# A transformer block with a mixture of experts as one program: slots reordered, and two stages joined

### What does this kernel compute?

```python
# 16 sequences x 512 tokens x 128 features, fp32
# 1. per sequence: three layer norms, a masked linear layer, attention with 16 heads of 8, an MLP of 512
out = layernorm(x, g1, b1) @ (sf_w * mask).T + sf_b;          x1 = x + out
out = attention(layernorm(x1, g2, b2))   # relu(scores) * causal, divided by its row sum, @ v, @ wo.T + bo
x2  = x1 + out
out = relu(layernorm(x2, g3, b3) @ ff1.T + ff1_b) @ ff2.T + ff2_b
x   = layernorm(x + x2 + out)            # 8192 tokens
# 2. mixture of 32 experts, 4 per token, within the best 4 of 8 groups; at most 1280 tokens per expert
scores = softmax(x @ wg.T);  w, idx = top4(scores masked by group);  w = w / (w.sum() + 1e-9)
y[token] += w * ((silu(xe @ w1[e]) * (xe @ w3[e])) @ w2[e])   # for each expert e, on its list of tokens xe
z = (silu(x @ sw1) * (x @ sw3)) @ sw2                         # shared expert
x = layernorm(x + y + z)
```

### What does the change do?

The two blocks become one, so that each engine goes on from its last piece of the sequence stage to its first of the expert stage with explicit waits (TensorE waits for the last readers of its PSUM banks). Buffers are laid out so that those of both stages share one block; the six tiles of the final result now lie on XE, SH and HT. Weights of the first four experts are loaded as soon as the last context product is done. The 16 indirect DMAs of a sequence go out by choice instead of by tile, the choice with the lowest expert number first (k = 3 is the lowest, since the slot numbers are sorted in descending order), and for the last sequence each choice has a semaphore of its own: expert 0's list is loaded when only k = 3 has been sent, expert 1's when k = 2 has too, and so on. Within the slots, VectorE issues the context products and the reciprocals first and the denominators last, the third norm and the sums of weights earlier; SyncE issues the stack copies ahead of the stores of x2 and xT; most routing works sit one slot earlier, and a few works of TensorE and ScalarE sit one slot later or earlier.

```diff
-PE_AT = {... "v": 0, "pv": (5, 6, 7, 7), "by_token": 9, "ct": 27, "wo": 28, "t3": 35, "ff1": (36, 37, 38, 38), "ff2": (41, 42, 43, 44), "t4": 53, "logits": 54, "counts": 66}
-ACT_AT = {... "q_part2": -8, "k_part2": -5, "save": 7, "ctT": 27, "n3T": 35, "h1": (36, 37, 38, 38), "x2T": 53, "exp": 57}
-DVE_AT = {... "v_out": 0, "den": 9, "rden": 10, "ctx": 11, "xm": 28, "stats2": 29, "aggr2": 30, "norm2": 33, ... "group_four": 57, "group_mark": 58, "group_left": 59, "masked": 60, "top": 61, "top_four": 62, "top_mark": 63, "sel": 64, "weight_sum": 65, "row": 66, "pos": 66, ...}
-POOL_AT = {... "x1b": -8, "xfb": -8, "q_less2": -7, "k_less2": -4, ...}
+PE_AT = {... "v": 1, "pv": (5, 6, 7, 7), "by_token": 9, "ct": 28, "wo": 29, "t3": 35, "ff1": (36, 37, 38, 39), "ff2": (41, 42, 43, 44), "t4": 52, "logits": 54, "counts": 66}
+ACT_AT = {... "q_part2": -6, "k_part2": -6, "save": 7, "ctT": 28, "n3T": 35, "h1": (36, 37, 38, 39), "x2T": 52, "exp": 60}
+DVE_AT = {... "v_out": 1, "den": 9, "rden": 10, "ctx": 11, "xm": 29, "stats2": 30, "aggr2": 31, "norm2": 33, ... "group_four": 56, "group_mark": 57, "group_left": 58, "masked": 59, "top": 60, "top_four": 61, "top_mark": 62, "sel": 63, "weight_sum": 64, "row": 65, "pos": 66, ...}
+POOL_AT = {... "x1b": -10, "xfb": -8, "q_less2": -7, "k_less2": -5, ...}
...
+        last_sent = [sem(f"last_sent{i}") for i in range(TOPK)]
...
+            sp.wait_ge(pv_done, 4 * NB)
+            for e in range(DEEP):
+                weights(e)
             for i in range(2):
-                sp.wait_ge(rows_sent[i], SENT * NB // 2)
                 sp.wait_ge(x2_stored[i], 16 * NB // 2)
             sp.wait_ge(xT_saved, 16 * NB)
+            sp.wait_ge(rows_sent[0], SENT * (NB // 2))
+            sp.wait_ge(rows_sent[1], SENT * (NB // 2 - 1))
             for e in range(NE):
                 after(sp, out_saved, (e - DEEP) * PER + 3)
+                if e < TOPK:
+                    sp.wait_ge(last_sent[TOPK - 1 - e], 16 * TILES)
                 sp.dma_start(LIST[q][:, :, :], slots_v[e]).then_inc(list_in[q], 16)
...
-                tile, k = divmod(at, TOPK)
+                k, tile = TOPK - 1 - at // TILES, at % TILES
+                sent = last_sent[k] if f.n == NB - 1 else rows_sent[f.par]
...
-                        after(pool, xs_ready, c.n - 1)
+                        after(pool, xm_ready, c.n - 1)
                         nc.gpsimd.tensor_tensor(X1B[c.par][:, :, :], X1[:, :, :], row_bc(BO), ALU.add)
...
                     last, owed = None, False
+                    for step, name in ((1, "rden"), (2, "ctx")):
+                        for hg in range(4):
+                            if q := due(b, s, DVE_AT[name] + 5 * hg):
+                                owed, last = owed or last is not None, context(q, hg, step)
...
-                    for step, name in enumerate(("den", "rden", "ctx")):
-                        for hg in range(4):
-                            if q := due(b, s, DVE_AT[name] + 5 * hg):
-                                owed, last = owed or last is not None, context(q, hg, step)
...
                         for t in range(TILES):
-                            nc.vector.max(GM8[:, t, :], GM[:, t, :])
+                            last_max = nc.vector.max(GM8[:, t, :], GM[:, t, :])
+                        last_max.then_inc(dve_slots, 1)
+                        ticks[0] += 1
...
                     if e := due(b, s, DVE_AT["group_four"]):
+                        after(dve, dve_slots, ticks[0])
                         last = nc.vector.memset(GM8[:, :, TOPG:8], OUT_OF_REACH)
...
+                    for hg in range(4):
+                        if q := due(b, s, DVE_AT["den"] + 5 * hg):
+                            owed, last = owed or last is not None, context(q, hg, 0)
...
+            pe.wait_ge(pos_ready, NB)
+            pe.wait_ge(lg_ready, NB)
+            pe.wait_ge(x2T_ready, NB)
+            pe.wait_ge(xf_ready, NB)
+            pe.wait_ge(o_saved, 4 * NB)
             transpose(0)
...
-        moe_scope.close()
```

More of the change, by code:

```diff
@@ L156, in build @@
         TICK, WARM = sb("TICK", [P, 1]), sb("WARM", [P, TILES])
+        ROWS = pair("ROWS", [P, TILES, ROW])
+        X2T = sb("X2T", [P, SEQ])
+        LG, ML = sb("LG", [P, TILES, NE]), sb("ML", [P, TILES, NE])
+        GM, GM8 = sb("GM", [P, TILES, GROUPS]), sb("GM8", [P, TILES, 8])
+        GR, KG = sb("GR", [P, TILES, GROUPS]), sb("KG", [P, TILES, GROUPS])
+        RMAX, NRMAX = sb("RMAX", [P, TILES]), sb("NRMAX", [P, TILES])
+        M8 = sb("M8", [P, TILES, 8])
+        MR = sb("MR", [P, TILES, NE])
+        SEL = sb("SEL", [P, TILES + 1, NE], BF16)
+        EXWM, ZW = sb("EXWM", [P, 2, TILES, NE]), sb("ZW", [P, 2, TILES])
+        EX, WM = EXWM[:, 0, :, :], EXWM[:, 1, :, :]
+        PB = sb("PB", [P, TILES, NE])
+        CARRY = sb("CARRY", [P, NE])
+        D8 = sb("D8", [P, TILES, 8])
+        IDX = pair("IDX", [P, TILES, TOPK], I32)
         seq_scope = ExitStack()
         place = seq_scope
+        ATT = pair("ATT", [P, 4, TILES * SEQ])
+        QS, KS = pair("QS", [P, NH2, SEQ], BF16), pair("KS", [P, NH2, SEQ], BF16)
         X, X1B, XFB = pair("X", [P, TILES, D]), pair("X1B", [P, TILES, D]), pair("XFB", [P, TILES, D])
@@ L272, in build, with ring @@
         SENT = 16 * TILES * TOPK
-        seq_block = seq_scope.enter_context(nc.Block())
-        @seq_block.sync
+        seq_scope.close()
+        place = ctx
+        DEEP, YDEEP = 4, 6
+        def ring(name, shape, dt=FP32, n=DEEP):
+            return [sb(f"{name}_{i}", shape, dt) for i in range(n)]
+        W1, W2, W3 = ring("W1", [P, D]), ring("W2", [P, D]), ring("W3", [P, D])
+        LIST, OUTB = ring("LIST", [P, CT, ROW]), ring("OUTB", [P, CT, D])
+        TAKEN, RANK, IDS = ring("TAKEN", [P, CT, NE], FP32, 2), ring("RANK", [P, CT], FP32, 2), ring("IDS", [P, CT], I32)
@@ new lines, in build @@
+        RSUM, WT = ring("RSUM", [P, CT], FP32, 2), ring("WT", [P, CT])
+        XE, SH, HT = pair("XE", [P, SEQ]), pair("SH", [P, SEQ]), pair("HT", [P, SEQ])
+        XSH, X2B = pair("XSH", [P, SEQ]), pair("X2B", [P, TILES, D])
+        ZX = sb("ZX", [P, NB, TILES, D])
+        YA, YB = sb("YA", [P, NB, TILES, D]), sb("YB", [P, NB, TILES, D])
+        RES = [tile[:, :].rearrange("p (t d) -> p t d", t=TILES) for tile in (*XE, *SH, *HT)]
+        SUMS = 8
+        FSTATS, FMV = ring("FSTATS", [P, TILES, 6], FP32, SUMS), ring("FMV", [P, TILES, 2], FP32, SUMS)
@@ new lines, in build @@
+        FVE, FRSTD, FSHIFT = (ring(n, [P, TILES], FP32, SUMS) for n in ("FVE", "FRSTD", "FSHIFT"))
+        list_in = [sem(f"list_in{i}") for i in range(DEEP)]
+        shared_in = [sem("shared_in0"), sem("shared_in1")]
+        scattered = [sem(f"scattered{i}") for i in range(DEEP)]
+        (tr_done, xe_ready, h_done, silu_done, ht_ready, ffn_done, out_saved, taken_ready, rank_ready, ids_ready) = (
+            sem(n) for n in ("tr_done", "xe_ready", "h_done", "silu_done", "ht_ready", "ffn_done", "out_saved",
+                             "taken_ready", "rank_ready", "ids_ready"))
@@ new lines, in build @@
+        rsum_ready, wt_ready = sem("rsum_ready"), sem("wt_ready")
+        ya_in, yb_in = [sem(f"ya_in{i}") for i in range(4)], [sem(f"yb_in{i}") for i in range(4)]
+        last_in = [sem(f"last_in{i}") for i in range(NB // 2)]
+        out_stored = [sem(f"out_stored{i}") for i in range(YDEEP)]
+        (plane_laid, zx_added, near_added, far_added, total_done, fstats_done, faggr_done, feps_added, frstd_ready,
+         shift_ready, res_ready) = (sem(n) for n in (
+            "plane_laid", "zx_added", "near_added", "far_added", "total_done", "fstats_done", "faggr_done",
+            "feps_added", "frstd_ready", "shift_ready", "res_ready"))
@@ new lines, in build @@
+        BY_PE, BY_DVE = range(4), range(4, 12)
+        SHARED = -1
+        CHUNKS = []
+        for e in range(NE):
+            CHUNKS += [(e, 0, 4), (e, 4, 4), (e, 8, 2), (SHARED, 2 * (e % 2), 2)]
+        PER = len(CHUNKS) // NE
+        NCH = len(CHUNKS)
+        OWN = [k for k, ch in enumerate(CHUNKS) if ch[0] != SHARED]
+        LISTED, SCATTERED = 16 * 4, 16 * CT
+        T_BANK, H1_BANK = [SC[:, 0, :], SC[:, 1, :]], [SC[:, 2, :], SC[:, 3, :]]
+        H3_BANK, OUT_BANK = [LA[:, :], LB[:, :]], [LC[:, :], O[:, :]]
@@ L277, in _ @@
+        SUM_BANK = [*T_BANK, *H1_BANK, *H3_BANK, *OUT_BANK]
+        block = ctx.enter_context(nc.Block())
+        @block.sync
         def _(sp):
@@ new lines, in _, with weights @@
+            run_sequences(iteration)
+            sp.wait_ge(pv_done, 4 * NB)
+            def weights(e):
+                for dst, src in ((W1, w1), (W3, w3), (W2, w2)):
+                    sp.dma_start(dst[e % DEEP][:, :], src[e]).then_inc(list_in[e % DEEP], 16)
+            for e in range(DEEP):
+                weights(e)
+            for i in range(2):
+                sp.wait_ge(x2_stored[i], 16 * NB // 2)
+            sp.wait_ge(xT_saved, 16 * NB)
+            sp.wait_ge(rows_sent[0], SENT * (NB // 2))
```

(223 more changed lines are left out.)

204 lines of the change are left out of this document (10 added, 194 removed).

### What did one profiled run look like?

The page is one execution under the profiler, slowest core; times in us unless marked ns, Lnnn a source line. Parts: engine busy times, 40 slices in busy tenths (PEclk is TensorE's granted clock), DMA queues, the critical chain, the costliest instruction groups (busy, mean ns, idle before and its releaser), DMA issues. The chain is left out here.

```text
span 1260.7 us, 23505 instructions
## 1 busy us (share of the span) xinstructions
PE 1014.9 (81%) x7800; PEld 588.4 (47%) x7800; DVE 715.0 (57%) x2733; ACT 503.0 (40%) x820; POOL 787.7 (62%) x888
## 2 busy tenths in 40 slices
PE   2668888788888888888888750499988988898696
PEld 1324454354445444544454440366756665565342
DVE  5545776676677667777776541155534433443376
ACT  1345554544554455545555310133332322232007
POOL 3213336746866685668666567377777777777757
PEclk9989999999999999999999965699998998899799
DMA  2566757824543444245424121657564455443596
GB/s 74 162 175 186 216 155 205 211 88 128 149 136 92 130 146 125 85 138 151 133 74 145 60 75 65 189 167 210 159 200 134 135 175 170 141 135 102 185 343 228
DMA packets 220004, 188.43 MB, mean 149 GB/s; under 512 B 19952, under 2 KB 194160, under 8 KB 219888
## 3 DMA queue, kind: packets, MB, share of 16 engines
q1 hardware_dynamic: 120560, 101.11, 26.9%
q10 hardware_dynamic: 76800, 43.59, 12.4%
q0 software_dynamic: 22528, 42.24, 10.2%
HBM read 63.59 MB, written 98.11 MB: 128 GB/s over the span
## 5 line engine op out<-in xcount | busy, mean ns | idle before, releaser
L1114 POOL DMA_INDIRECT y<-OUTB,IDS x320 | 306.5, 958 | 116.4 <-issue 95.1
L369 POOL DMA_INDIRECT slots<-ROWS,IDX x256 | 252.9, 988 | 78.7 <-issue 78.7
L903 PE MATMUL O<-ATT,VONE 128*9 128x512 f32 (+3 forms) x2048 | 179.3, 446 | 19.3 <-ACT ATT L719 18.5
L494 DVE SCALAR_TENSOR_TENSOR ATT<-SC,CAUSAL 128x512 f32<-128x512 f32 x256 | 164.4, 684 | 52.6 <-PE SC L871 45.3
L716 ACT ACTIVATE ATT<-SC 128x1024 f32<-128x1024 f32 x128 | 131.1, 1024 | 130.6 <-PE SC L871 129.9
L871 PE MATMUL SC<-QS,KS 64*128 64x128 bf16 (+1 forms) x2048 | 128.7, 237 | 35.0 <-DMA KS<-KP 28.5
L350 POOL TENSOR_TENSOR VE<-MV,EPS 128x4 f32<-128x4 f32 x64 | 12.9, 202 | 226.8 <-DVE MV L471 226.5
L1151 ACT ACTIVATE SH<-SC 128x256 f32<-128x256 f32 (+1 forms) x128 | 62.8, 490 | 206.5 <-PE LA L1271 121.9
L871 PEld LDWEIGHTS SC<-QS,KS 64*128 64x128 bf16 x2048 | 59.1, 95 | 131.4 <-issue 62.5
L1279 PEld LDWEIGHTS LC<-W,HT 128*128 128x128 f32 x384 | 57.7, 211 | 70.1 <-DVE HT L1206 46.6
L1270 PE MATMUL SC<-XE,W 128*128 128x512 f32 (+1 forms) x192 | 89.1, 548 | 0.0
(11 more groups left out here) (214 smaller groups left out, 1891.3 us busy)
## 6 DMA issues: line engine op xcount, KB each, us to landing
LIST<-slots SPq DMA_DIRECT2D x32, 810.0 KB
slots<-FILL ACTq DMA_DIRECT2D x64, 324.0 KB, 4.2
y<-FILL ACTq DMA_DIRECT2D x32, 512.0 KB, 3.8
QS<-QP SPq DMA_DIRECT2D x96, 128.0 KB
KS<-KP SPq DMA_DIRECT2D x96, 128.0 KB
YA<-y SPq DMA_DIRECT2D x8, 1024.0 KB, 10.5
W<-in_w_dram SPq DMA_DIRECT2D x96, 64.0 KB
slots<-FILL ACTq DMA_DIRECT2D x32, 162.0 KB
```

The source lines that it names most:

```text
L369: pool.indirect_dma_start(out=slots[:, :], out_offset=bass.IndirectOffsetOnAxis(ap=IDX[f.par][:, tile, k:k + 1], axis=0), in_=ROWS[f.par][ ...
L494: last = nc.vector.scalar_tensor_tensor(out=att_diagonal(hg, side, h), in0=SC[:, 2 * (s % 2) + side, :].rearrange("p (k q) -> p k q", k=TI ...
L903: last = nc.tensor.matmul(O[32 * i:32 * i + DH + 1, key * P:SEQ], VONE[b.par][:, key, 4 * hg + i, :], att, start=key == 0, stop=key == 2)
L1114: pool.indirect_dma_start(out=y4[:, :], out_offset=bass.IndirectOffsetOnAxis(ap=IDS[q][:, tile:tile + 1], axis=0), in_=OUTB[q][:, tile, :] ...
```

### What were the times without the change?

| | |
|---|---|
| median of 3 runs | 1265.23 us (1262.98 to 1267.93) |
| the profiled execution's own time / its span | 1263.56 us / 1260.7 us |
| busy: PE, DVE, ACT, POOL | 81%, 57%, 40%, 62% of the span |
| mean granted TensorE clock | 0.937 |
| indirect DMAs, sequence stage (L369) | 256, 252.9 us busy, 988 ns each |
| indirect DMAs, expert stage (L1114) | 320, 306.5 us busy, 958 ns each |

### What happened to the run time?

Run time went down by 1.0%.

| | before | after |
|---|---|---|
| median | 1267.93 us (1262.98 to 1269.68, 7 runs) | 1257.22 us (1242.15 to 1258.49, 7 runs) |
| ratio after / before | | 0.9897, 95% interval 0.9855 to 0.9939 |
| profiled execution's own time / span | 1263.56 / 1260.7 us | 1258.49 / 1256.2 us |
| busy: PE, DVE, ACT, POOL | 81%, 57%, 40%, 62% | 82%, 61%, 40%, 63% |
| mean granted TensorE clock | 0.937 | 0.921 |

The change is faster by 1.0%, 10.7 us by the medians, where 23 us had been forecast. The two profiled executions are less far apart, 5.1 us, as that of before lies near the fastest of its kernel's runs and that of after is the slowest of its seven. The seam did what was forecast. This is the timeline of after at the seam (start, duration, engine, line, operation, idle before); it answers to the earlier trace rows.

The account below looks back on a forecast made before the run. GpSimd's scatters were taken to pace the expert stage, so the end moves with the first of them. From 1265 us, 15 at the seam and 8 in the sequences were subtracted, giving 1242 us, range 1224 to 1254.

Parts of the forecast that it names:

- The seam: Between sequence and expert stage: GpSimd's idle time falls from 19.2 to about 4 us, 15 us saved, up to 19.
- What bounds it: Expert stage: GpSimd's 320 scatters take about 404 us whatever other engines do; the end moves with its first expert scatter.
- The sequences, 8 us saved: Sequence stage: denominators last and the third norm earlier give back waits, 0.5 us for each of 16 sequences, 8 us.
- The way to the other side: Sequence stage: works a slot later and late denominators make TensorE wait 1.5 us more per sequence, 24 us, giving 1274.

### Why was the prediction wrong?

The prediction was 1242 us, with a range of 1224 to 1254; 1257.22 us was measured.

**The main cause.** The seam saved what was forecast, 17.6 us, but the new order of works within the slots made the sequence stage end 10.6 us later: from the first of the 16 sequences to the last it took 654.0 us instead of 636.5. The cost is TensorE's clock. In the changed kernel it falls to the lower level about once per sequence (granted clock 0.92 instead of 1.00 over three whole sequences), so that the same matmuls take 39.4 us per sequence instead of 36.9, while TensorE's idle time stays at 5.0 to 5.2 us. With two useless matmuls put into the 2.0 us in which TensorE waits once per sequence for VectorE's third norm, the changed kernel took 1226.5 us instead of 1257.2. What makes this wait is that the third norm, moved to the front of its slot, starts with three works of GpSimd on 128x512 elements: 3.92 us instead of 2.0 to 2.4. With that norm alone put back, the kernel took 1227.4 us.

**What bounds it: right.** The forecast said that GpSimd's scatters pace the expert stage, 404 us at 1.26 us each, and that the end moves with the first of them. It came 7.0 us earlier (808.48 for 815.47 us), and the last one 6.9 (1211.31 for 1218.24 us).

**The seam, 15 us: right, a little low.** GpSimd's idle time fell from 19.17 to 1.54 us, 17.6 us. The forecast counted 3.12 us from the end of the last sequence's fourth row DMA to the load of the first expert's list; it took 1.4; that no end of a block lies between them any more is the likely reason. From the load to the first result it allowed 16.05 us at most, which took 15.3. With the seam alone the kernel took 1248.2 us, against 1265.0 for the kernel before beside it.

**The sequences, 8 us saved: this step failed.** The forecast counted "0.5 us for each of 16 sequences" from VectorE's 28.9 us of waits at the denominators and TensorE's 7.7 us at the third norm. The first wait did fall, to 6.5 us; the second rose to 14.1. What was missed is that the length of the norm isn't fixed: it depends on what GpSimd does at the time, and moving the norm earlier moved it into GpSimd's run. With GpSimd's four 128x512 works of a sequence replaced by ones on 128x4 elements, the norm in its new place took 1.12 us and TensorE's wait for it was gone. Nor did the sum have a term for the clock. The gain of the order itself was real: with the two useless matmuls in the gap a sequence took 41.6 us, 0.5 less than the 42.1 before, as forecast, and with the norm put back 41.2. The clock took 2.8 us and left a loss of 2.3 in each of the last eight sequences. The rest of the reordering was worth more than the 8 us forecast: the seam alone took 1248.2 us, and the changed kernel with only the norm put back 1227.4.

**The way to the other side.** It named the works moved a slot later and the late denominators, 1.5 us of waiting more per sequence, 24 us in all. The size of the loss, 17.5 us, came near by luck, as it came by another way: with all of those works left where the change puts them and only the norm moved back, there was no loss, and TensorE waits no more in the changed kernel than before.

**How the parts add up in the profiles.** VectorE writes the values (VONE) once per sequence. The first is written 0.7 us later than before; fifteen sequences cost 17.5 us; from the last VONE to the first expert scatter it is 113.2 us instead of 138.4, 25.2 less. Of these 17.6 are the seam, and about 2 come from VONE being written a slot later; the other 5 or so lie in the draining of the last sequences. With the seam alone, tables and order as before, this stretch was 20.9 us shorter than before, 17.9 of them GpSimd's idle time, so 3 of the 5 come without the reordering; the rest wasn't tested. Together 0.7 + 17.5 - 25.2 = -7.0 us.

**The range** rested on a loss by waiting and left out that the clock is a second state that a small wait can switch. The seven runs of the changed kernel go with it: mean granted clocks of 0.921 to 0.924 go with 1255.8 to 1258.5 us, 0.929 with 1249.7 and 0.937 with 1242.15, the time that was forecast.

### What carries over to other kernels?

Before a work of VectorE is moved, look at what GpSimd does at that moment, and compare the lengths of the same instruction in different places (one of the norm's four took 0.34 and 1.20 us here): a work that comes sooner but meets GpSimd's tiles can end later, and delays all that stand behind it. Count TensorE's busy time per iteration, not only its waits: when idle time stays and busy time grows with the same matmuls, look at the granted clock. Here it was worth 2.8 us of a sequence's 44.4 to fill one wait of 2.0 us with useless matmuls, and 3.1 us to put the norm back, which shortened that wait by only 0.4. When two changes come together, time each alone; here joining the stages gave 17 us by itself, and the moved norm lost 30 of the 38 us that the whole would have won without it.

### What did the runs show of the hardware?

VectorE's tensor_scalar on 128x128 fp32, of which its third norm (NORM_D) has four, took 0.34 us alone, and 1.20 us in the median beside GpSimd's works of 128x512, each about the length of one of these (1.26 us). This is the view of NORM_D's instructions in 436 to 604 us (duration in ns: smallest, median, largest), in the changed kernel and in the one in which GpSimd works on 128x4 elements:

```profile
L605 DVE TENSOR_SCALAR NORM_D<-XM,MV,RSTD x16: 334/1195/1440, 454.0 to 590.7; 128x128 f32<-128x128 f32 x16
```
```profile
L618 DVE TENSOR_SCALAR NORM_D<-XM,MV,RSTD x16: 339/342/347, 456.7 to 573.0; 128x128 f32<-128x128 f32 x16
```

The Trainium skill (SBUF — State Buffer, section SBUF: two separate sides) says that VectorE and GpSimd share a pair of memory ports as an exclusive lock: where a VectorE instruction runs in a mode that uses two ports, or has two inputs in SBUF, whichever of it and GpSimd's instruction starts first holds the pair for its whole instruction, and the other is blocked. Beside the works on 128x512 elements these runs agree, if the norm runs in such a mode, which no trace shows: one norm instruction for each of GpSimd's works, 3.92 us beside three and, with X1B put back among them, 4.76 beside four. Beside the work on 128x4 elements they don't: it lasts 1.0 us, and the norm instructions beside it took 0.34 us, so that there GpSimd held nothing up for its whole instruction.

TensorE's clock fell with no wait longer than 2.01 us, after waits of 0.85, 1.32 and 2.01 us within 17 us. How long it stayed down was not the same for the same waits: behind 0.84, 1.31 and 2.00 us at 310 to 327 us it was 0.84 and 0.82 in the two stretches of 5 us from 325 on, and the sequence took 43.1 us; behind the three waits that end at 503.20 it was 0.75 and 0.57 in the two from 500 on, and the sequence took 44.4. With the norm put back the waits at the same three places were 0.84, 1.32 and 1.60 us, and from 340 to 625 us it stayed up. The Trainium skill (TensorE: Matmul & The Clock Gate, section HAM oscillation — how this bites in real kernels) tells of a kernel whose clock fell anew in each tile of its loop; the trace here shows the same pattern, about once in each sequence, behind waits for another engine instead of a DMA.
